# An attention and mixture-of-experts layer on eight cores: chunks 0 to 2 projected per weight piece, the last chunk's heads in four banks, and a few DMAs in another place

## The chip, the cores and the metric

One Trainium2 chip, eight cores. Each core runs the same program on one batch element of 2048 tokens and its own copy of the result; nothing is exchanged between them. The metric is the device time of the slowest core in microseconds. The kernel before took 1468.01 us in the median of three runs (1466.96 to 1473.92).

## The reference, cut to what matters

```python
mod = (silu(c) @ wmod).reshape(8, 6, 1, 1024)      # sa, ca, ga, sb, cb, gb
h = layernorm(x) * (1 + ca) + sa
q, k, v = h @ Wq.T, h @ Wk.T, h @ Wv.T             # 4 heads, 256 wide (v: 512)
g = log_sigmoid(h @ Wgk1.T @ Wgk2.T + b) / 32
# per head: S_t = diag(exp(g_t)) S_{t-1} + k_t v_t^T ;  o_t = q_t^T S_t
o = o * rsqrt(mean(o * o) + eps) * rms_w
x = x + ga * ((o * silu(h @ Wg.T)) @ Wout.T)       # ga, gb: clamped to |.| >= 0.25
h = layernorm(x) * (1 + cb) + sb
# router: the two best of 8 experts, gates normalized over the two
x = x + gb * sum_e gate_e * (gelu(h @ w1[e]) @ w2[e])    # hidden width 2048
```

x is (8, 2048, 1024) in float32, the weights are float32 in memory and are cast to bf16 on their way in.

## The kernel before, in words

**The attention stage** works on 16 chunks of 128 tokens. For a chunk it normalizes x (`stats1`, `normalize`), transposes it on TensorE (PE) and scales it into hT, and projects it with 16 products of 8 matmuls each (`project`, L624): two for queries and two for keys (weights wqk), four for values (wv), four for the gate (wg), the low-rank decay apart. Heads follow (`head`: two matmuls against the carried state Sb, one against the masked scores, two for the new state), then the gated result is transposed, scaled into ogT and multiplied with Wout in two halves of 16 matmuls (`out_half`). The residual row is stored as y, normalized again (`normalize2`, L1551) into a bf16 row, transposed into h2T and sent through the router. `top2`, `rank` and `positions` compute where each token's row goes in an expert-sorted table in memory, xrows, and POOL scatters the row there with two indirect DMAs (`scatter_rows`, L467). `normalize2(c)` writes one of two row buffers, so it waits until the scatter of chunk c-2 has landed.

**The expert stage** works through 39 slots of 128 gathered rows in two queues (an expert's w1 and w2 in bf16 fill wqk and wv, or wg and wo): first product, gelu on ScalarE (ACT), transposes, second product, gate, and an accumulating scatter into y. The first and last expert's weights are cast from float32 directly; those of the six others are cast into memory beforehand (`precast`, 72 pieces of 512 KB, six per loop step).

**Order.** Each engine executes its own list in order; semaphores join them. The lists are written out by hand. The start (chunks 0, 1 and 2) has a list of its own on each engine, then a loop runs over i = 3 to 14. In step i the engines do chunk i+1's projections, chunk i's heads, chunk i-1's output product and residual, and chunk i-2's rank and scatter. Chunk 15's heads and what remains of 14 and 15 stand behind the loop (the tail of the attention).

**At the start** the weights come over POOL's DMA queue: wmod for sa and ca (mst1, 8 x 512 KB), wqk, wv, wg (4 pieces of 1 MB each as landed). Chunks 0 and 1 are projected with each weight piece as it lands (`early_values`, `early_gate`), their heads follow in two groups among the gate products (`early_head`), and chunk 2 is projected after that from the whole weights. The rest of wmod (mst2, 8 x 768 KB) goes through three staging buffers inside wo, and Wout itself (4 pieces, `wout_piece`) can only be loaded when these are free. All of them stand in this part of POOL's list:

```python
g.wait_ge(t_m1, 8)
for k in range(8):
    if k >= 3:
        g.wait_ge(t_m2, k - 2)
    g.dma_start(out=mst2[k % 3]...)
g.wait_ge(t_g, 8); wout_piece(0)
g.wait_ge(t_o, 8); g.wait_ge(t_m2, 8)
for j in range(1, 4): wout_piece(j)
precast(0, 3)
```

and the loop's part of POOL is, in step i: the residual adds of chunk i-1, a wmod piece for gb, six precasts, and the scatter of chunk i-2. In step 3 the scatter of chunk 0 stands between the precasts and the scatter of chunk 1. The output's dump rows (two stores of 512 KB of zeros, L374) go out on SyncE's (SP's) queue right at the start. VectorE (DVE) does the state updates, gates, normalizations and evictions of hT, ogT and h2T; ACT the exponentials, value copies, SiLU, squares and roots.

## Time and profile before

| | |
|---|---|
| Median of three runs | 1468.01 us (1466.96 to 1473.92) |
| Profiled execution, span of its slowest core | 1450.8 us |
| Spans of all eight cores | 1414.2 to 1450.8 us |
| PE busy | 1258.2 us, 87% |
| DVE, ACT, POOL busy | 670.7, 436.3, 529.2 us |
| DMA | 192.7 MB, mean 133 GB/s |
| Chain that ended last | PE 72%, DMA 9%, DVE 9%, issue 6% |

The profiled execution is a separate one; what is recorded of it is the span from the first to the last instruction of each core, and the runs' times hold what lies around that too. A stage's start and end below are read from the span's zero on the slowest core (core 3). The mean granted clock is a share of TensorE's full 2.4 GHz, so 0.50 is its lower level of 1.2 GHz. The DMA share is the mean busy share of the core's 16 DMA engines.

### The profile page before, as it was taken

What the parts mean: (1) busy time and instruction counts of PE and PEld (TensorE: products, weight loads), DVE (VectorE), ACT (ScalarE), POOL (GpSimd) and SP (SyncE); (2) the same over time, 40 slices, a digit from 0 to 9 for tenths busy, and PEclk for the clock granted to TensorE, in tenths of its full rate; (3) what the DMA queues carried; (4) which work ended last, traced back from release to release, by engine and by line L of the source; (5) the groups of instructions that cost most, each with busy time, mean ns of one, the idle gap of its engine ahead of it and who ended that gap; (6) DMA issues with size and microseconds to landing.
All of it is one profiled execution on the core that took longest, in us unless ns stands there. A gap on an engine that the chain in (4) does not pass through costs nothing.

```text
span 1450.8 us, 23516 instructions; the slowest of 8 cores (1414.2 to 1450.8 us)
## 1 busy us (share of the span) xinstructions
PE 1258.2 (87%) x7554; PEld 615.6 (42%) x7554; DVE 670.7 (46%) x1744; ACT 436.3 (30%) x860; POOL 529.2 (36%) x566
## 2 busy tenths in 40 slices
PE   1677888499999999999972899999999998999996
PEld 1233433144444444444441444544443444444443
DVE  1334255366667766666656433323332333323331
ACT  1245332255555555455530111111111111111110
POOL 3000102022211112222202576666656665666651
PEclk9998898799999999999996899999998999999999
DMA  9996993748999998887698699528974886266222
GB/s 195 162 167 110 155 157 81 102 67 119 123 130 131 122 136 123 128 130 115 103 166 157 124 169 281 80 37 240 217 155 101 218 235 108 38 179 133 41 35 44
DMA packets 70518, 192.70 MB, mean 133 GB/s; under 512 B 41821, under 2 KB 42205, under 8 KB 59008
## 3 DMA queue, kind: packets, MB, share of 16 engines
q0 software_dynamic: 64640, 171.89, 68.9%
q1 hardware_dynamic: 5760, 19.31, 4.9%
q8 instruction: 66, 1.08, 0.3%
q14 instruction: 52, 0.43, 0.1%
HBM read 576.22 MB, written 76.09 MB: 450 GB/s over the span
## 4 chain that ended last, share of the span: by engine, by line
PE 72%; DMA 9%; DVE 9%; issue 6%; ACT 2%; POOL 1%; DVEq 1%; another core or an unknown queue 0%; ACTq 0%; POOLq 0%
PE R L1126 18%; PE R L624 16%; PE SB L1149 9%; PE SA L1149 9%; PE R L694 7%; PE T L588 4%; DMA mst<-wmod 4%; DMA xrows<-row,posi 3%; PE O L588 2%; DVE sg L1462 1%; DVE U L1452 1%; PE O L640 1%; DVE kd L1621 1%; DMA wo<-w2t 1%; DMA wv<-w2b,widx 1%
## 5 line engine op out<-in xcount | busy, mean ns | idle before, releaser
L1408 ACT ACTIVATE he<-R 128x512 bf16<-128x512 f32 x156 | 91.3, 597 | 549.1 <-PE R L1126 365.0
L467 POOL DMA_INDIRECT xrows<-row,posi x28 | 28.2, 1009 | 384.5 <-DVE posi L1603 341.2
L1126 PE MATMUL R<-wqk,hT 128*128 128x512 bf16 x672 | 161.7, 385 | 5.6 <-DVE hT L1477 3.3
L1126 PE MATMUL R<-wg,hT 128*128 128x512 bf16 x576 | 143.2, 390 | 6.1 <-issue 5.9
L1477 DVE TENSOR_SCALAR hT<-T,modc 128x128 bf16<-128x128 bf16 x424 | 111.5, 334 | 70.4 <-PE T L588 52.1
L1953 DVE SCALAR_TENSOR_TENSOR yb<-SA,gate,gbc 128x512 f32<-128x512 f32 x39 | 29.3, 750 | 232.8 <-PE SB L1149 147.4
L1149 PE MATMUL SA<-wv,heT 128*128 128x512 bf16 x336 | 127.6, 380 | 1.9 <-DVE heT L1946 1.5
L1149 PE MATMUL SB<-wv,heT 128*128 128x512 bf16 x336 | 127.4, 379 | 0.0
L624 PE MATMUL R<-wv,hT 128*128 128x512 bf16 x448 | 105.7, 384 | 21.9 <-DVE kd L1621 21.9
L694 PE MATMUL R<-wo,ogT 128*128 128x512 bf16 x496 | 117.1, 386 | 4.4 <-DVE ogT L1575 3.3
L1946 DVE COPY heT<-O 128x1024 bf16<-128x1024 bf16 x78 | 53.0, 689 | 136.6 <-remote 80.0
L1149 PE MATMUL SA<-wo,heT 128*128 128x512 bf16 x288 | 112.4, 390 | 3.9 <-DMA wo<-w2t 2.6
L1149 PE MATMUL SB<-wo,heT 128*128 128x512 bf16 x288 | 112.3, 390 | 2.4 <-issue 2.1
L624 PE MATMUL R<-wg,hT 128*128 128x512 bf16 x448 | 103.4, 379 | 0.0
L624 PE MATMUL R<-wqk,hT 128*128 128x512 bf16 x448 | 103.2, 383 | 0.0
L510 POOL DMA_INDIRECT wqk<-w1b,widx x80 | 79.4, 993 | 47.1 <-issue 17.5
L1126 PEld LDWEIGHTS R<-wqk,hT 128*128 128x128 bf16 x672 | 63.7, 99 | 75.1 <-issue 12.3
L577 POOL DMA_INDIRECT y<-yb,sidx x39 | 63.0, 1617 | 59.3 <-DVE yb L1953 21.0
L1126 PEld LDWEIGHTS R<-wg,hT 128*128 128x128 bf16 x576 | 55.3, 100 | 66.4 <-issue 15.1
L510 POOL DMA_INDIRECT wg<-w1b,widx x68 | 67.4, 991 | 35.0 <-issue 14.2
L1258 ACT ACTIVATE Sb<-U,ebl 128x512 bf16<-128x512 f32 x120 | 77.2, 713 | 0.2 <-DVE U L1448 0.2
L624 PEld LDWEIGHTS R<-wv,hT 128*128 128x128 bf16 x448 | 43.0, 99 | 69.7 <-issue 24.8
(313 smaller groups left out, 1954.6 us busy)
## 6 DMA issues: line engine op xcount, KB each, us to landing
w1b<-w1t POOLq DMA_DIRECT2D x48, 512.0 KB, 23.0
w2b<-w2m POOLq DMA_DIRECT2D x24, 512.0 KB, 15.4
xring<-x SPq DMA_DIRECT2D x18, 512.0 KB, 20.3
y<-xring SPq DMA_DIRECT2D x16, 512.0 KB, 7.6
mst<-wmod POOLq DMA_DIRECT2D x8, 768.0 KB, 13.4
mst<-wmod POOLq DMA_DIRECT2D x8, 512.0 KB, 26.0
wqk<-WqkT POOLq DMA_DIRECT2D x4, 1024.0 KB, 52.2
wv<-WvT POOLq DMA_DIRECT2D x4, 1024.0 KB, 76.2
```

Source lines behind the costliest of these rows:

```text
L510: g.indirect_dma_start(out=w1q[QUEUE[s]][:, j * 4096:(j + 1) * 4096], out_offset=None, in_=w1g_d, in_offset=bass.IndirectOffsetOnAxis(widx ...
L577: g.indirect_dma_start(out=y_d, out_offset=bass.IndirectOffsetOnAxis(sidx[:, s % 4:s % 4 + 1], 0), in_=yb[s % 4], in_offset=None, compute_ ...
L588: mm = pe.transpose(dst[:, k * 128:(k + 1) * 128], src[:, (k0 + k) * 128:(k0 + k + 1) * 128], identb)
L624: mm = pe.matmul(bank, h[:, k * 128:(k + 1) * 128], w[:, w0:w0 + 512], start=(k == 0), stop=(k == 7))
L694: mm = pe.matmul(bank, ogT[:, k * 128:(k + 1) * 128], wo[:, w0:w0 + 512], start=(k == 0), stop=(k == 15))
L1126: mm = pe.matmul(R[(4 * s + j) % 3], hT2[s % 2][:, k * 128:(k + 1) * 128], w1q[q][:, w0:w0 + 512], start=(k == 0), stop=(k == 7))
L1149: mm = pe.matmul(Y2[hf], heT[:, f * 128:(f + 1) * 128], w2q[q][:, w0:w0 + 512], start=(f == 0), stop=(f == 15))
L1258: act.activation(out=Sb[:, kb * 512:(kb + 1) * 512], in_=U[:, kb * 512:(kb + 1) * 512], func=AF.Copy, scale=ebl[:, G % 4 * 8 + kb:G % 4 * ...
L1408: act.activation(out=he[s % 2][:, j * 512:(j + 1) * 512], in_=R[(4 * s + j) % 3], func=AF.Gelu).then_inc(a_he, 1)
L1477: mm = ve.tensor_scalar(out=dst[:, k * 128:(k + 1) * 128], in0=src[:, k * 128:(k + 1) * 128], scalar1=col(c_scale, k), scalar2=col(c_bias, ...
L1946: ve.tensor_copy(out=heT[:, u * 1024:(u + 1) * 1024], in_=Th2[u]).then_inc(v_heT, 1)
L1953: ve.scalar_tensor_tensor(out=yb[s % 4][:, hf * 512:(hf + 1) * 512], in0=Y2[hf], scalar=gate[:, s % 4:s % 4 + 1], in1=gbc[:, hf * 512:(hf ...
```

## The change

- **Start.** Chunk 2 joins chunks 0 and 1: for each piece of wv and wg three products are made (`early_values(h, 2)`, `early_gate(h, 2)`), and chunk 2's two query products stand behind gate pieces 0 and 1. It is given buffers of its own (values in sg, gate in sgx, which lies in x slot 2). Chunk 3 is normalized and transposed among the gate products, into hTt, and projected while chunk 2's heads run. The early heads move behind all gate products and are interleaved with chunk 2's keys and chunk 3's values.
- **wmod and Wout.** mst2 gets a fourth buffer at wo's start. Each piece is summed by DVE (`mod_add`) and not in a PSUM bank. Loads 3 to 7 wait for less, and Wout piece 3 goes before 1 and 2.
- **SP.** x chunks 2 and 3 are loaded later in the start, x 2 is loaded twice, and the dump stores move behind the store of chunk 11.
- **Step 3 of the loop.** `scatter_rows(0)` ahead of the precasts; chunk 0's and 1's rows are transposed into the heads' banks, and ACT evicts their h2T; route and rank of chunk 0 use OB[0].
- **Tail.** Chunk 15's four heads go into four banks in a row; chunk 14's output product (half 0) stands behind them, the other half behind chunk 15's transposes; chunk 15's ogT goes into v. ACT evicts chunk 14's h2T.
- **Expert 0's w2.** Piece 2 is loaded between the scatters of chunks 14 and 15, piece 3 behind the first gathers.

The diff, cut to its core:

```diff
@@ sync
-                for c in range(1, 4):
-                    load_x(c, c)
-                sp.wait_ge(p_z, 1)
-                for t in range(2):
-                    sp.dma_start(out=y_d[N + t * 128:N + (t + 1) * 128, :], in_=gbc).then_inc(d_dump, 16)
+                load_x(1, 1)
+                sp.wait_ge(d_m1[5], 16)
+                load_x(2, 2)
+                sp.wait_ge(d_wqk[3], 16)
+                load_x(3, 3)
...
                 store_y(0)
+                sp.wait_ge(t_Tog, 6)
+                load_x(2, 2)
                 store_y(1)
...
+                    if c == 11:
+                        sp.wait_ge(p_z, 1)
+                        for t in range(4):
+                            sp.dma_start(out=y_d[N + t // 2 * 128:N + t // 2 * 128 + 128,
+                                                 t % 2 * 512:t % 2 * 512 + 512], in_=gbz).then_inc(d_dump, 16)
@@ gpsimd
                 for k in range(8):
-                    if k >= 3:
-                        g.wait_ge(t_m2, k - 2)
+                    if k == 3:
+                        g.wait_ge(t_g, 11)
+                    elif k > 3:
+                        g.wait_ge(t_m2, 5 if k == 7 else k - 3)
...
-                g.wait_ge(t_g, 8)
+                g.wait_ge(t_g, 12)
                 wout_piece(0)
+                g.wait_ge(t_m2, 7)
+                wout_piece(3)
                 g.wait_ge(t_o, 8)
                 g.wait_ge(t_m2, 8)
-                for j in range(1, 4):
-                    wout_piece(j)
+                wout_piece(1)
+                wout_piece(2)
...
                         gb_piece(i - 3)
+                    if i == 3:
+                        scatter_rows(0)
...
                     precast(3 + (i - 3) * 6, 9 + (i - 3) * 6)
...
-                    if i == 3:
-                        scatter_rows(0)
                     scatter_rows(Rr)
                 scatter_rows(13)
-                first_w2(0, (2, 3))
                 scatter_rows(14)
+                first_w2(0, (2,))
                 scatter_rows(15)
...
                 next_w1(0)
+                first_w2(0, (3,))
@@ tensor, start
                 early_values(0, 0)
                 early_values(0, 1)
+                early_values(0, 2)
...
-                for n in range(4):
-                    early_gate(n)
+                for h in range(NH):
+                    pe.wait_ge(d_wg[h], 16)
+                    early_gate(h, 0)
+                    if h == 3:
+                        pe.wait_ge(v_U, 8)
+                        mod2_piece(0, SB)
+                    early_gate(h, 1)
+                    early_gate(h, 2)
+                    if h == 0:
+                        pe.wait_ge(v_am, 2)
+                        project(OB[0], wqk, 0, hT).then_inc(t_q, 1)
+                    elif h == 1:
+                        pe.wait_ge(a_ebl, 3)
+                        project(OB[1], wqk, 1, hT).then_inc(t_q, 1)
+                        pe.wait_ge(v_xn, 4)
+                        pe.wait_ge(v_kdT, 2)
+                        transposes(T, xn, 8).then_inc(t_Tx, 1)
+                    elif h == 2:
+                        pe.wait_ge(v_hT, 4)
+                        pe.wait_ge(v_U, 7)
+                        low_rank(SA, hTt)
+                    else:
+                        pe.wait_ge(v_inner, 4)
+                        mod2_piece(1, SA)
+
+                pe.wait_ge(v_mod, 2)
                 early_head(0)
...
@@ tensor, step 3
+                        pe.wait_ge(v_xn2, 1)
+                        transposes(Th2[0], row[0], 8).then_inc(t_Th, 1)
...
+                    if i == 3:
+                        pe.wait_ge(a_h2T, 1)
+                        pe.wait_ge(d_rt, 16)
+                        route(OB[0][:, 0:8])
...
+                        transposes(Th2[1], row[1], 8).then_inc(t_Th, 1)
+                        rank(0, OB[0], 8)
+                    pe.wait_ge(v_am, G + 1)
                     gate_logits(R[2], innerT, 1)
@@ tensor, tail
                 scores(R[2])
+                pe.wait_ge(v_U, 8 * (NCH - 1))
+                for h in range(NH):
...
+                    attend(HB[h], am, v, h, True)
                 pe.wait_ge(v_ogT, 30)
                 pe.wait_ge(v_lg, 14)
                 out_half(0, R[0])
-                head(15, 0)
-                head(15, 1)
-                pe.wait_ge(v_m, 29)
-                out_half(1, R[0])
-                head(15, 2)
-                head(15, 3)
...
+                transposes(Th2[0], sg, 8, 8).then_inc(t_Tog, 1)
+                out_half(1, R[2])
...
+                out_part(0, R[0], 8, 16, (v[:, 0:1024], v[:, 1024:2048])).then_inc(t_out, 1)
+                out_part(1, SA, 0, 16, (v[:, 0:1024], v[:, 1024:2048])).then_inc(t_out, 1)
@@ scalar
+                def evict_h2(c):
...
+                    for k in range(8):
+                        mm = act.activation(out=h2T[:, k * 128:(k + 1) * 128],
+                                            in_=Th2[c][:, k * 128:(k + 1) * 128], func=AF.Identity,
+                                            scale=modc[:, 32 + k:33 + k], bias=modc[:, 24 + k:25 + k])
+                    mm.then_inc(a_h2T, 1)
@@ vector
+                def mod_add(k, bank):
...
+                        ve.tensor_tensor(out=modc[:, 16:40], in0=modc[:, 16:40], in1=bank[:, 0:24],
+                                         op=ALU.add).then_inc(v_mod, 1)
```

## Rows read from the trace of the kernel before

**Rows 1.** Spans and mean granted TensorE clock: the slowest core

```profile
core 3: 1450.8 us, clock 0.948
```

**Rows 2.** Windows: length, busy us of PE, PEld, DVE, ACT, POOL; PEclk, DMA share, GB/s

```profile
52.50:105.10 52.60, 40.01 (x225) 18.17 (x225) 16.81 (x29) 21.87 (x41) 0.00 (x0) 0.97 1.02 167
105.10:137.00 31.90, 24.49 (x103) 10.16 (x100) 9.38 (x14) 21.37 (x41) 0.00 (x0) 0.84 0.87 142
137.00:233.90 96.90, 81.87 (x598) 41.23 (x597) 44.83 (x82) 30.73 (x62) 6.25 (x12) 0.88 0.74 123
233.90:304.40 70.50, 42.96 (x270) 21.20 (x268) 34.45 (x98) 22.60 (x49) 8.61 (x11) 0.78 0.57 86
304.40:343.90 39.50, 38.22 (x249) 18.67 (x246) 27.63 (x68) 21.45 (x45) 7.94 (x11) 1.00 0.78 107
383.40:422.80 39.40, 38.12 (x245) 18.58 (x243) 27.62 (x68) 21.37 (x44) 8.02 (x11) 1.00 1.00 133
740.50:802.90 62.40, 23.86 (x147) 12.46 (x148) 39.27 (x149) 7.72 (x21) 14.47 (x16) 0.70 0.89 169
```

**Rows 3.** PE's waits, 234 to 304 us: total us, times, longest

```profile
PE R L624 <- DVE kd L1621: 21.7, 1, 21.7
PE O L676 <- DVE run L1594: 3.2, 1, 3.2
PE O L682 <- DVE maskb L1541: 2.4, 1, 2.4
```

**Rows 4.** Timeline of DVE in step 3: start, us, what

```profile
284.58 0.81 DVE L1551 TENSOR_SCALAR row<-xring,sm 128x1024 bf16<-128x1024 f32 x1 [21.81 <-DMA xrows<-row,posi]
```

**Rows 5.** Timeline of POOL in step 3: last precast, second scatter of chunk 0

```profile
248.12 0.49 POOL L447 DMA_DIRECT2D w2b<-w2m  x1
...
252.18 1.00 POOL L467 DMA_INDIRECT xrows<-row,posi  x1 [0.27 <-issue]
```

**Rows 6.** Timeline of PE, start and slot 0's second product

```profile
76.65 3.61 PE L624 MATMUL R<-wv,hTs 128*128 128x512 bf16 x16 [2.61 <-DMA wv<-WvT]
...
142.06 0.61 PE L588 MATMUL T<-consb,sg 128*128 128x128 bf16 x8
...
144.26 0.74 PE L597 MATMUL O<-siluc,mst 128*128 128x1 bf16 x24
...
822.67 0.38 PE L1149 MATMUL SA<-wv,heT 128*128 128x512 bf16 x1
```

**Rows 7.** PE's waits, 50 to 137 us

```profile
PE R L624 <- DMA wv<-WvT: 6.6, 3, 2.6
```

**Rows 8.** The Wg loads: first and last issue, time to landing

```profile
L399 POOL DMA_DIRECT2D wg<-WgT x4: 707/719/732, 11.6 to 13.1; - x4
...
DMA to landing us min/median/max: 90.5/98.7/107.3
```

**Rows 9.** PE's waits, 137 to 234 us

```profile
PE O L597 <- DMA mst<-wmod: 6.6, 3, 2.9
```

**Rows 10.** Timeline of ACT, a small and a 512-column ACTIVATE

```profile
254.84 0.20 ACT L1202 ACTIVATE ebl<-R 128x8 f32<-128x8 f32 x1
254.89 0.63 ACT L1224 ACTIVATE junk<-O 128x512 bf16<-128x512 f32 x1
```

**Rows 11.** Timeline of DVE, an h2T eviction of the tail

```profile
778.77 2.11 DVE L1477 TENSOR_SCALAR h2T<-T,modc 128x128 bf16<-128x128 bf16 x8
```

**Rows 12.** Timeline of DVE, last row normalized and last position

```profile
774.45 0.81 DVE L1551 TENSOR_SCALAR rowl<-xring,sm 128x1024 bf16<-128x1024 f32 x1 [0.79 <-ACT sm L1249]
...
785.55 0.17 DVE L1603 CAST posi<-sm 128x2 int32<-128x2 f32 x1 [0.17 <-DVE sm L1599]
```

**Rows 13.** Timeline of POOL: last scatter, first gather, a w1 piece

```profile
787.90 0.96 POOL L467 DMA_INDIRECT xrows<-rowl,posi  x1 [0.27 <-issue]
795.92 1.04 POOL L503 DMA_INDIRECT rg<-xrows,gidx  x1 [7.05 <-DMA xrows<-rowl,posi]
...
813.16 0.60 POOL L428 DMA_DIRECT2D wg<-w1t  x1
```

More of the change, by code:

```diff
@@ L243, in build_program @@
         d_m1 = [sem("d_m1%d" % k) for k in range(8)]
-        d_m2 = [sem("d_m2%d" % k) for k in range(3)]
+        d_m2 = [sem("d_m2%d" % k) for k in range(4)]
         d_gb = sem("d_gb")
@@ L701, in _ @@
                 pe.wait_ge(d_c, 64)
-                for c in range(3):
+                for c in range(2):
                     pe.wait_ge(v_xn, c + 1)
@@ new lines, in _ @@
+                pe.wait_ge(a_v, 15)
+                cumulate(R[1], gl, 1)
+                pe.wait_ge(a_em, 7)
+                chunk_decay(R[2], gl)
+                pe.wait_ge(a_v, 16)
+                mod2_piece(5, R[0])
+                pe.wait_ge(v_kdT, 3)
+                pe.wait_ge(v_mod, 6)
+                scores(R[0])
+                pe.wait_ge(a_em, 8)
+                project(R[1], wqk, 0, hTt).then_inc(t_q, 1)
+                head(2, 0)
+                pe.wait_ge(a_ebl, 4)
+                mod2_piece(6, R[2])
@@ L1269, in _ @@
                 act.preload_act_table_set("natural_log_exp_and_others")
-                for c in range(3):
+                for c in range(2):
                     rstd1(c)
@@ L1316, in _ @@
-                for h in range(NH):
+                act.preload_act_table_set("silu_and_others")
+                act.wait_ge(v_xn, 3)
+                for n in range(12):
+                    silu_gate(n, R[n % 3], sg3[n % 3], n // 3)
+                act.preload_act_table_set("natural_log_exp_and_others")
+                act.wait_ge(a_ebl, 2)
+                for h in range(NH):
+                    square(2 * h, OB[0], ss8[:, 2 * h:2 * h + 1])
+                    square(2 * h + 1, OB[1], ss8[:, 2 * h + 1:2 * h + 2])
+                    roots(2 * h + 2, rso8[:, 2 * h:2 * h + 2], ss8[:, 2 * h:2 * h + 2], 0)
+                    scaled_state(1, [h])
+                    if h < 2:
+                        softplus(6 + h, R[h], gl)
+                    elif h == 2:
+                        act.wait_ge(t_o, 2)
+                        act.wait_ge(t_st, 5)
+                        value_copy(12, R[1], v, 0)
@@ L1317, in _ @@
+                for h in range(1, NH):
                     act.wait_ge(t_o, 2 * h + 2)
                     act.wait_ge(t_st, 5 + h)
[L1319 to L1326 removed]
@@ L1639, in _ @@
                 chained(ve.tensor_copy(out=run, in_=eoff))
-                for c in range(3):
+                for c in range(2):
                     stats1(c)
@@ new lines, in _, with early_gated @@
+                ve.wait_ge(t_ebl, 3)
+                normalize(3)
+                for hf in range(2):
+                    decayed_q(4 + hf, OB[hf], qe, 4 + hf)
+                ve.wait_ge(t_Tx, 4)
+                evict_mod(hTt, T, 8, 0).then_inc(v_hT, 1)
+                inner(3, SA, innerT)
+                mod_add(0, SB)
+                mod_add(1, SA)
+                def early_gated(h):
+                    for c in range(2):
+                        gated_head(OB[c], sg3[c], rso8[:, 2 * h + c:2 * h + c + 1], h, h + 1, 3 * h + c + 1)
@@ L1729, in _ @@
+                gated(2, 3)
+                copy_kdT(3)
+                ve.wait_ge(v_mod, 8)
+                ve.tensor_scalar_add(modc[:, 32:40], modc[:, 32:40], 1.0)
+                evict_og1(0)
+                clamp(modc[:, 16:24], modc[:, 16:24])
+                ve.wait_ge(a_gl, 8)
+                spread(16, 0).then_inc(v_dga, 1)
+                evict_og1(1)
                 ve.wait_ge(t_ebl, 4)
                 normalize(4)
-                ve.wait_ge(v_gbc, 2)
-                for hf in range(2):
-                    add_out(0, hf, R[hf])
-                    residual(0, hf)
@@ L1736, in _ @@
-                stats2(0)
-                evict_og(1, 0)
-                evict_og(1, 1)
-                mask_scores(3)
-                for hf in range(2):
-                    add_out(1, hf, R[hf])
-                    residual(1, hf)
-                evict_og(2, 0)
-                evict_og(2, 1)
-                normalize2(0)
-                stats2(1)
+                ve.wait_ge(t_ga, 1)
+                ve.tensor_copy(out=gbc[:, 0:512], in_=R[1]).then_inc(v_gbc, 1)
+                spread(16, 1).then_inc(v_dga, 1)
@@ L1747, in _ @@
+                ve.wait_ge(t_ga, 2)
+                ve.tensor_copy(out=gbc[:, 512:1024], in_=R[0]).then_inc(v_gbc, 1)
                 ve.wait_ge(t_Tx, 5)
@@ L1749, in _ @@
                 evict_mod(hT, T, 8, 0).then_inc(v_hT, 1)
+                ve.wait_ge(v_gbc, 2)
+                add_out(0, 0, R[2])
+                residual(0, 0)
+                add_out(0, 1, R[1])
+                residual(0, 1)
+                evict_og(2, 0)
+                stats2(0)
+                add_out(1, 0, R[0])
+                residual(1, 0)
+                evict_og(2, 1)
+                normalize2(0)
+                add_out(1, 1, R[2])
+                residual(1, 1)
+                stats2(1)
                 for i in range(3, 15):
@@ L1924, in _ @@
                 ve.wait_ge(v_tab, 1)
-                for s in range(4):
-                    ve.wait_ge(d_y[s], 64)
+                ve.wait_ge(d_y[0], 64)
                 slot_columns(0)
```

596 lines of the change are left out of this document (276 added, 320 removed).

## The prediction

> **What bounds the kernel now.** I read the cores first, then the windows by stage, then TensorE's (PE's) waits in the stages that are longer than their work, and last the queues and engines that end those waits. The slowest core spans 1450.8 us [rows 1]; of two stages of the same loop, one takes 70.5 us and the next 39.5 us [rows 2]. The windows say where a change can pay. In the steady steps PE is busy 38.2 of 39.5 us at full clock: nothing to win. Four stretches are loose: 105 to 137 (24.5 of 31.9 us), 137 to 233.9 (81.9 of 96.9 us, clock 0.88), loop step 3 (43.0 of 70.5 us) and the tail of the attention (23.9 of 62.4 us) [rows 2]. From 52.5 to 105 the DMA share is 1.02 at 167 GB/s: the weights set the pace there, and PE has work for only 40.0 of 52.6 us [rows 2].
>
> In loop step 3 PE idles 27.5 us, of which 21.7 for the decayed keys and 5.6 for the rank of chunk 0 [rows 3]. The decayed keys are not the cause: VectorE (DVE) works in order and stands 21.81 us ahead of them at L1551, waiting for the scatter of chunk 0 [rows 4]. POOL issued the second DMA of that scatter at 252.18, right behind the six precasts of 512 KB of which the last went out at 248.12 [rows 5]; it landed only about 284.6. Its queue is served in order, so the scatter waited for 3 MB.
>
> **Part 1, three chunks per weight piece.** A matmul takes 0.215 us to the next (16 are 3.61, and the last one's 0.38 shows its end), a product of 8 of them 1.72, a transpose of 8 blocks 0.44 (0.61 with its end), a wmod piece 0.60 (0.74 with its end) [rows 6]. From the first value product at 76.65 to 105.1 there are 28.5 us: 8 products (13.8), 4.0 of waits for Wv pieces after the first (6.6 less 2.6) [rows 7], and 10.7 of the rest, chain waits included. The new order puts 26 products there and before the end of the gates (12 values, 12 gates, 2 of chunk 2's queries), plus two wmod pieces and a transpose and low rank (2.1): 26 x 1.72 + 10.7 + 2.1 = 57.5, so to 134.2. The two dump stores (1 MB) leave the front for the step of chunk 11, and x chunks 2 and 3 are put off; at 167 GB/s 1 MB is 6.3 us, and SP's loads cost less than POOL's casting ones, so I take 4 us off the arrival of the weights (bounds 0 and 9). PE ends this part at 130.2. The last gate piece lands at 13.1 + 107.3 = 120.4 now [rows 8], so some 116.4, and 3 products and two wmod pieces behind it give 123: PE, not DMA, is the later one.
>
> What is left to PE before the loop: 4 early heads (24 matmuls, 5.2), 14 products (24.1), 4 output products of 16 matmuls (13.8), 6 wmod pieces (3.6), 11 transposes (4.8), chunk 2's heads (4.3), the two f32 broadcasts (1.7), small ones (2.0): 59.5, to 189.7. Waits and slow clock come on top. Now they are 15.0 us idle in 137 to 233.9 [rows 2], 6.6 of them for wmod pieces [rows 9], and the same count for that stage (24 products, 4 output products and the small ones) gives 73.5 us at full clock where PE was busy 81.9: 8.4 us went to the lower clock level (1.2 GHz; the mean granted clock is 0.88 [rows 2]), which follows the idle stretches. With a fourth staging buffer, and loads that may start when 11 gate products are done, the 6.6 should go and the low clock behind it. I keep 13 (bounds 0 and 23): the loop starts at 202.7 instead of 233.9, **31.2 us** (bounds 21 and 44). Costs of nothing: four more value copies and four more SiLUs of ScalarE (some 0.6 each [rows 10]) lie beside 1.72 us products; the mod2 sums of DVE are adds of 24 columns.
>
> The check is POOL's queue. It carries five wmod pieces of 768 KB and four Wout pieces of 1 MB, 8.1 MB or 49 us at 167 GB/s, and 1.5 MB of x, 9 us. The queue ran empty near 133 before (share 0.87 of 31.9 us from 105.1 [rows 2]), now at some 129: done at 187. The last two Wout pieces are held by the wait for all eight wmod pieces; piece 7 is computed near 171, and 12.6 us later they are in, at 184 to 187. PE asks for the last at 202.7 less three output products and two transposes, 191.5. So it is covered, with 4 us to spare. SP gets a new wait (the sixth output transpose) ahead of loading x 2 again; y of chunk 1 is queued behind it, and chunk 2's residual on POOL waits for that load. It is issued near 200 and wanted near 207, just covered.
>
> **Part 2, loop step 3.** The scatter of chunk 0 goes ahead of the six precasts. Only 256 KB of wmod is in front, so it lands some 3 to 9 us after its issue; DVE asked 10.6 us after the issue (284.58 less 21.81, against 252.18 [rows 4, 5]). What is late next is nothing on that queue: the precasts (19 us) are done before the scatter of chunk 1 is issued at the step's end. The rank and the route go into OB[0] and OB[1], and h2T of chunks 0 and 1 is evicted by ScalarE in 8 ACTIVATEs of 128x128. No row has that shape; 128x8 takes 0.20 and 128x512 takes 0.63 [rows 10], so 1.6 to 5.0 us each; I take 2.4, near the small end by size. DVE's cost now is 2.11 [rows 11]. The Trainium skill ("ScalarE: Activation LUTs", What ACT_TABLE_LOAD costs and Rules for kernel authors) speaks against this part, and no run so far shows the shape: cheap elementwise work belongs on VectorE, and an ACTIVATE with two pointer operands comes, estimated from its figures, to some 0.39 us back to back, 3.1 us for eight. By the page the sum would be 0.7 us worse here and 0.7 in the tail.
>
> The step then is the steady 39.5, 1.0 for two routes, a rank and two transposes, and 3.5 of waits on the h2T and rank chain (bounds 0.5 and 9.5): 44 us instead of 70.5, **26.5 us** (bounds 20.5 and 29.5).
>
> **Part 3, the tail.** Before, the last normalize on DVE starts at 774.45, 33.9 us after the stage's start at 740.5, and the last position is written at 785.55 [rows 12]. In the new order PE does scores (0.4), 12 attend matmuls (2.6), four output products (13.8) and two transposes (0.9) almost in a row, 17.7, and waits 0.7 for the mask and 1.2 for DVE's first half of ogT and the first add: 19.6. The add, residual, two statistics and their sum, and two roots on ScalarE are seven short instructions, each 0.2 to 0.8 like those of [rows 10, 12], 4.9 with the hand-overs; the normalize starts at 24.5, 9.4 us earlier. The chain from there to the last position (11.1) is unchanged but for an h2T eviction that leaves it for ScalarE; I take nothing for that. The first gather went out at 795.92, 7 us behind the last scatter, issued at 787.90 for 0.96 us [rows 13]: w2 pieces 2 and 3 were still landing (share 0.89 over the stage [rows 2]). Piece 3 now goes behind the gathers, 6.3 us less in front; piece 2 stays in front of the last scatter, so both the chain and the queue move by some 9. **9.3 us** (bounds 3 and 13). The moved piece: it will be issued where a w1 piece is at 813.16 [rows 13], and is wanted 24 matmuls after 822.67 [rows 6], at 827.9: 14.7 us for a 1 MB load, 6.3 by rate. Covered.
>
> **The sum.** 31.2 + 26.5 + 9.3 = 67.0 us on the profiled execution: 1450.8 becomes 1383.8. The median of the runs, 1468.0, lies 17.2 above the span; I keep that: **1401 us**.
>
> **Rivals.**
> - The front is fed too late. The wait for eight wmod pieces holds two Wout pieces; five products each held by short waits move piece 7 to 180, or ScalarE (22 of 52.6 us busy before in 52 to 105, more now) drags. Price: the lower bound of part 1, 10 us, and 3 of part 2: 1414. For it: the bytes stay the same and have 31 us less; against: a share of 0.74 in 137 to 233.9 [rows 2] left 25 us of the queue empty.
> - The stall only moves. The front's bytes and the step's own 0.57 x 70.5 = 40 us of DMA work [rows 2] must now fit in 44 us, since the stall no longer drains the queue, and chunk 1's scatter may be the late one in step 4. Price: the 21.8 us once, 1423. Against: the share in steps 4 to 6 is 0.78 to 1.00 [rows 2] with no such wait.
> - Slower: if the queue never drains, the wait comes back in steps 3 to 6, where a share of 1.00 already stands in step 5 [rows 2]. Four times 21.8 is 87.2 against a gain of 67.0: 1488. It decides from the point where a step's precasts and loads take the queue longer than the 39.5 us step, 6.6 MB at 167 GB/s; six precasts and one x are 3.7 MB, and the rest are small packets.
> - The tail gives nothing: the first gather stays bound by the queue behind piece 2, or piece 3 needs over 14.7 us. 1410.
> - The change doesn't do what it says: the scatter moved ahead still follows three earlier precasts and the Wout pieces. These are issued near 172, 13 us of Wout and 10 of precasts, landed near 197, before the scatter at 212; this is in the second rival.
>
> **How the numbers follow.** Forecast (1384 to 1413) 0.69; late front 0.12; moved stall 0.09; tail 0.06; slower 0.02; about nothing 0.02. 1401 is the likeliest case. All three good bounds together lie 13, 3 and 4 us below it, 1381; on the other side the range takes in the late front, the tail and the moved stall one at a time, up to 1424, but not two of them together. Range 1381 to 1424. A measurement of this kernel tells about 0.5%, 7.3 us, from no change. Faster by more than that 0.96, within 0.02, slower 0.02.
>
> **What would show it.** Right: no DVE wait over 3 us on the row scatters at L1551's successor; step 3 at 42 to 47 us; the loop's first output product at 197 to 210 us; mod2 pieces never ended by DMA; the first gather some 46 us after chunk 15's scores, where it was 55.4. Wrong: PE waiting for Wout pieces ahead of the loop; a DMA wait of rows in step 4; PE's second product of slot 0 waiting for w2's last piece; ScalarE's h2T over 4 us.

## The result and the profile after

The changed kernel took 1439.2 us in the median of four executions (1423.2 to 1533.8), the kernel before 1471.0 beside it. Some executions of either kernel are disturbed on one half of the chip and are left out of every comparison: without them the ratio is 0.969, 95% interval 0.961 to 0.976. Forecast were 1401 us and a range of 1381 to 1424. Two later timings of the same kernel, with more executions, gave 0.964 (0.959 to 0.969) and 0.964 (0.960 to 0.969), and medians of 1417 and 1422 us: some 50 us faster, where 67 were forecast.

First the cores of the profiled execution. Cores 4 and 5 ran the front at a lower clock, cores 6 and 7 the end, so I read core 3, which before was the slowest.

```profile
core 3: 1413.7 us, clock 0.961
core 4: 1402.8 us, clock 0.938
...
core 7: 1426.9 us, clock 0.939
```

The windows of core 3 after; columns as in [rows 2].

```profile
73.50:109.80 36.30, 29.30 (x157) 13.45 (x158) 9.97 (x17) 15.28 (x28) 0.00 (x0) 0.95 1.01 169
109.80:138.80 29.00, 28.29 (x184) 13.56 (x185) 4.85 (x14) 10.45 (x17) 1.11 (x3) 0.95 0.79 138
138.80:211.40 72.60, 64.31 (x477) 32.59 (x478) 48.27 (x90) 34.61 (x76) 5.13 (x10) 0.95 0.89 142
211.40:262.20 50.80, 43.64 (x278) 21.40 (x277) 32.06 (x80) 26.71 (x63) 8.07 (x11) 0.90 0.83 148
262.20:301.70 39.50, 38.21 (x248) 18.68 (x245) 27.63 (x68) 21.45 (x45) 8.08 (x11) 1.00 0.77 112
697.00:755.10 58.10, 21.99 (x147) 11.71 (x148) 36.69 (x141) 10.52 (x29) 14.65 (x15) 0.70 0.89 166
```

VectorE in step 3 has no wait for the scatter left; its first normalize there waits for ScalarE, where [rows 4] had 21.81 us for the rows of chunk 0:

```profile
219.11 0.81 DVE L1579 TENSOR_SCALAR row<-xring,sm 128x1024 bf16<-128x1024 f32 x1 [2.72 <-ACT sm L1260]
```

The loop starts at 211.4 instead of 233.9, step 3 takes 50.8 us instead of 70.5, a steady step is still 39.5, and from chunk 15's scores to the first expert product it is 58.1 instead of 62.4. That makes 47.8 us by the first expert product (755.1 against 802.9), yet the span of this core fell by 37.1 only: its expert stage took 10.7 us more, at a time when the change has little left to do there.

One core of one execution is too thin for that, so the same marks were read from PE's timeline of every core that was not at a lower clock, in this and in all later profiled executions. Means over the cores, in us; "loop" is the start of step 3, "middle" steps 4 to 14, "tail" from chunk 15's scores to the first row gather, "rest" from there to the end, on the quicker half of the chip (which half that is differs from chip to chip; the last section has the difference). Means are good to some 0.5 us, as a few matmul records are missing from the traces:

| kernel | cores | loop | step 3 | middle | tail | first gather | rest |
|---|---|---|---|---|---|---|---|
| before | 8 | 231.8 | 68.4 | 438.7 | 55.5 | 794.3 | 623.9 |
| changed, first | 6 | 207.5 | 50.1 | 435.6 | 53.3 | 746.5 | - |
| changed, again | 6 | 207.2 | 50.3 | 436.2 | 53.5 | 747.3 | 629.2 |
| changed, third | 8 | 208.5 | 49.8 | 436.5 | 51.8 | 746.6 | 622.1 |

The first gather comes 47.0 to 47.8 us earlier every time, and the rest is as long as it was (622 to 629 against 624). The extra 10.7 us of core 3 are on the slower half, where cores 0 and 1 had 12.3 and 10.4 us more from the first gather on, and core 2 had 2.9 less. In the two later timings the time fell by 51 to 54 us, more than the first gather's 47 to 48, so on the slowest core too nothing of this size is left.

### The profile page after: what moved, and what is told of

Same layout as the page of the kernel before. It is cut to its first block, busy times and chain, and to the rows that moved or that the text cites. A ratio compares the mean times of both kernels' runs of the same rounds, so it can differ in the third digit from the quotient of the medians.

```text
span 1426.9 us, 23525 instructions; the slowest of 8 cores (1386.9 to 1426.9 us)
## 1 busy us (share of the span) xinstructions
PE 1278.7 (90%) x7553; PEld 622.9 (44%) x7553; DVE 667.0 (47%) x1727; ACT 439.7 (31%) x876; POOL 529.3 (37%) x566
## 4 chain that ended last, share of the span: by engine, by line
PE 66%; DMA 13%; DVE 9%; issue 6%; ACT 3%; POOL 2%; DVEq 1%; ACTq 0%; another core or an unknown queue 0%; POOLq 0%
PE R L1137 17%; PE R L644 15%; PE SA L1160 8%; PE SB L1160 8%; PE R L710 7%; DMA y<-yb,sidx 4%; PE T L609 3%; DMA wqk<-w1b,widx 3%; DMA mst<-wmod 2%; PE O L609 2%; DVE U L1480 1%; DMA wo<-WoutT 1%; DVE sg L1490 1%; DMA xrows<-rowl,posi 1%; PE O L660 1%
## 5 line engine op out<-in xcount | busy, mean ns | idle before, releaser
L1137 PE MATMUL R<-wg,hT 128*128 128x512 bf16 x576 | 146.8, 401 | 2.3 <-DMA wg<-w1b,widx 2.3
L1160 PE MATMUL SA<-wv,heT 128*128 128x512 bf16 x336 | 134.2, 399 | 5.0 <-DMA wv<-w2m,widx 3.6
L1160 PE MATMUL SB<-wv,heT 128*128 128x512 bf16 x336 | 134.2, 399 | 0.0
L1160 PE MATMUL SA<-wo,heT 128*128 128x512 bf16 x288 | 116.0, 403 | 2.5 <-DMA wo<-w2t 1.6
L1160 PE MATMUL SB<-wo,heT 128*128 128x512 bf16 x288 | 116.1, 403 | 0.0
L710 PE MATMUL R<-wo,ogT 128*128 128x512 bf16 x448 | 105.7, 385 | 1.1 <-DMA wo<-WoutT 1.1
L644 PE MATMUL R<-wv,hT 128*128 128x512 bf16 x416 | 96.3, 379 | 0.2 <-DVE kd L1663 0.2
L644 PE MATMUL R<-wg,hT 128*128 128x512 bf16 x416 | 96.3, 379 | 0.0
L1137 PEld LDWEIGHTS R<-wg,hT 128*128 128x128 bf16 x576 | 56.3, 102 | 64.5 <-issue 31.3
L710 PEld LDWEIGHTS R<-wo,ogT 128*128 128x128 bf16 x448 | 41.7, 99 | 52.3 <-issue 9.2
## 6 DMA issues: line engine op xcount, KB each, us to landing
wv<-WvT POOLq DMA_DIRECT2D x4, 1024.0 KB, 72.6
```

Of the source, the lines that this page charges most:

```text
L644: mm = pe.matmul(bank, h[:, k * 128:(k + 1) * 128], w[:, w0:w0 + 512], start=(k == 0), stop=(k == 7))
L710: mm = pe.matmul(bank, og[k // 8][:, k % 8 * 128:(k % 8 + 1) * 128], wo[:, w0:w0 + 512], start=(k == 0), stop=(k == 15))
L1137: mm = pe.matmul(R[(4 * s + j) % 3], hT2[s % 2][:, k * 128:(k + 1) * 128], w1q[q][:, w0:w0 + 512], start=(k == 0), stop=(k == 7))
L1160: mm = pe.matmul(Y2[hf], heT[:, f * 128:(f + 1) * 128], w2q[q][:, w0:w0 + 512], start=(f == 0), stop=(f == 15))
```

## The experiments

Each kernel was timed against the kernel before, on the same chip, in three or five rounds. Ratios have their 95% interval; the marks are means over cores as in the table above.

**The changed kernel again.** Theory A: the attention stages gave what can be had, and chance took some back in the first trace. No edit.

> The changed kernel itself, again, to learn how much one execution differs from the next. Theory A (the attention stages gave about 48 us on the slowest core of the trace, and the expert stage, which the change hardly touches, took back about 11 of them by chance): the first row gather goes out near 748 us of core 3's span every time, within 3 us, while the expert stage differs from execution to execution and from core to core by 10 us and more; time 1415 to 1435. Rival B (the expert stage is longer because of the change, by its new order of gathers): the expert stage of core 3 is again 8 to 12 us longer than the 648 us of before, and core 1's too. The sentence of the prediction that set the time 17.2 us above the span expects 17 us between the slowest span and the time; theory A expects under 3.

0.964 (0.959 to 0.969); executions of 1411.8 to 1420.0 us. The first gather is in the table's third line. The time lies 1.5 to 1.7 us above the slowest span in every execution, before and after, and not 17. The kernel before had slowest spans of 1460 to 1479 us here; the profiled one, 1450.8, was simply a quick one. Rival B falls on the quicker half of the chip: there the rest took 629.2 us with the new order of gathers, and 630.5 with the old order in the next run, on the same chip. On the slower half it is less clear: the two traces with the old order have 648 and 652 us there, those with the new order 654 to 664, most of them on other chips. What speaks against the rival there is the time: from the next run's kernel to this one it fell by 37 us (1454.7 to 1417.2), and the first gather came 36 us earlier (782.9 to 747.3).

**The scatter's place alone, on the kernel before.**

```diff
+                    if i == 3:
+                        scatter_rows(0)
                     precast(3 + (i - 3) * 6, 9 + (i - 3) * 6)
...
-                    if i == 3:
-                        scatter_rows(0)
```

> The kernel before with one edit: the scatter of chunk 0 goes ahead of the six precasts of loop step 3. Theory A: the 21.8 us wait of DVE on it goes, a wait under 3 us or none is left, and step 3 falls from 70.5 us to 49 to 53 (what was measured in the changed kernel is 50.8, with 7.1 us of waits on the h2T and rank chain and some 4 us at the lower clock): 17 to 21 us off the time. As predicted in the text on record: 44 us, 26.5 us off. Rival (the stall only moves): the scatter of chunk 1 or the weights of a later step make PE wait in step 4 or 5, under 8 us off.

0.990 (0.985 to 0.995). Step 3 fell from 68.4 to 47.5 us (core 3: 47.4), and DVE no longer waits for the scatter at all. PE's waits in that step, core 3 (line, ended by, total, times, longest):

```profile
PE O L676 <- DVE run L1594: 3.2, 1, 3.2
PE O L682 <- DVE maskb L1541: 2.4, 1, 2.4
PE T L588 <- DVE qeT L1630: 1.0, 1, 1.0
```

The 21.7 us of [rows 3] are gone, and the two waits of the rank chain, 3.2 and 2.4, stand as they did. Of the 20.9 us some 15 reached the time; in the trace the middle took 4 us more (443.1) and the tail 1, with single stalls that the profile puts to issue.

**The tail alone, on the kernel before**, run twice. The edit takes the whole of part 3 (four banks, output product 14 behind the heads, ScalarE's h2T, w2 pieces and gathers in the new order).

> The kernel before with the tail part alone: heads of chunk 15 in four banks, output product 14 behind them, ScalarE's h2T eviction, the last w2 pieces around the last scatter, all gathers ahead of the first w1 piece. Theory A: last position 35 to 36 us after the scores of chunk 15 (45.0 before), but the first gather 50 to 52 us after them (55.4 before), since the last scatter now stands 1 MB behind in POOL's queue: 3 to 6 us off. As predicted: 9.3 us off, first gather at 46.

> The tail part alone on the kernel before, a second time, since the first one's profiled execution was disturbed on six cores. Theory D: the first gather 50 to 53 us behind the scores where it was 53 to 60 (mean 55.5), and 1 to 4 us of that left in the time. As predicted 9.3 us; by the first timing 7, with an interval from 1 to 14.

0.995 (0.991 to 1.000) and 0.996 (0.991 to 1.001). The last scatter is issued 9 us earlier, as forecast, but the first gather comes only 4.4 us earlier (second run: 51.1 behind the scores, 55.5 before). By the time it is 6 to 7 us, and one of the two intervals still holds 1.

**w2 piece 2 behind the gathers, on the changed kernel.**

```diff
                 scatter_rows(14)
-                first_w2(0, (2,))
                 scatter_rows(15)
...
                 gather_rows(4)
+                first_w2(0, (2,))
```

> The changed kernel with w2 piece 2 issued behind the five row gathers instead of between the scatters of chunks 14 and 15. Theory A (the last scatter waits for that 1 MB): the 12.2 us between the last scatter's issue and the first gather fall to 5 to 7, the first gather goes out 44 to 46 us after the scores, piece 2 still lands before its matmuls: 5 to 7 us faster than the changed kernel. Rival (the scatter is late for its own sake, or for the w2 pieces 0 and 1 in front): the gap stays over 10 us, within 2 us of the changed kernel.

0.966 (0.962 to 0.970): no faster than the changed kernel, though the gather came as forecast, 45.3 us behind the scores, with 7.0 us between the last scatter's issue and the gather where it is 14 to 15. So the megabyte in front was the wait, and taking it away bought nothing that the times resolve: the rest grew, 632.9 against 629.2 us on the quicker half in the same session.

**Both queue orders later.** As above, and the second queue's w1 pieces go behind slot 2's gathered weights and w2 piece 3.

> The changed kernel with w2 piece 2 behind the row gathers (as in the run with piece 2 late) and with the w1 piece of the second queue, wanted only near 800, behind the gathers of slot 2's weights and w2 piece 3. Theory A (with piece 2 late the first gather came 5 to 6 us earlier, but PE gave 3 to 5 of it back in longer waits for the gathered w1 weights and for w2's last pieces, since POOL's queue is full there): the first gather stays at 43.5 to 47 us behind the scores, the waits for the gathered w1 weights and w2 together fall from 6 to 9 us to under 4, and it is 3 to 7 us faster than the changed kernel. Rival (the queue is simply full, every order moves the same bytes): the waits only change place, within 2 us of the run with piece 2 late.

0.966 (0.961 to 0.970). The tail is 44.4, the first gather 735.1, the rest 627.3. PE's waits in the first 60 us from the first gather, core 1 of this kernel:

```profile
PE T L608 <- DMA rg<-xrows,gidx: 13.6, 1, 13.6
PE R L1136 <- DMA wqk<-w1b,widx: 7.3, 1, 7.3
PE R L1136 <- DVE hT L1504: 3.3, 2, 2.5
```

and of the changed kernel (third):

```profile
PE T L609 <- DMA rg<-xrows,gidx: 22.4, 1, 22.4
PE R L1137 <- DVE hT L1505: 3.3, 2, 2.5
PE R L1137 <- DMA wqk<-w1b,widx: 1.1, 1, 1.1
```

Of 8.8 us less for the rows, 6.2 come back as a wait for slot 2's w1. Its gathers can go out only when PE has used slot 1's buffer; the first of them, in this kernel and in the changed one:

```profile
756.16 1.02 POOL L529 DMA_INDIRECT wqk<-w1b,widx  x1 [1.11 <-PE R L1136]
765.86 1.03 POOL L530 DMA_INDIRECT wqk<-w1b,widx  x1 [1.62 <-PE R L1137]
```

It goes out 9.7 us earlier, but PE starts on slot 2 only 3.6 us earlier (775.86 against 779.44 us): 19.7 us behind that gather instead of 13.6, with 3 MB of other weights issued just ahead of it instead of 2. The rival of the expectation holds.

**w2 pieces 2 and 3 both ahead of the last two scatters, on the changed kernel**, as the kernel before had them.

> The changed kernel with w2 pieces 2 and 3 both ahead of the last two scatters, as in the kernel before, everything else as changed. Theory D (the start of the expert stage is paced by the weights of slot 2, whose transfers begin when PE frees the buffers, so what the gather gains or loses is partly returned): the last scatter stands behind one more MB, the first gather comes 3 to 7 us later than in the changed kernel (55 to 59 us behind the scores), PE's wait for the gathered w1 weights shrinks, and the stretch from the first gather to the end gets 2 to 5 us shorter: 1 to 4 us slower in all. Rival (each us of the gather is a us of the time): 5 to 7 us slower.

0.967 (0.961 to 0.972). The tail is 57.9, the first gather 751.4, some 5 us later, and the rest is not shorter (623.6, on the quicker half): here each us counts, and theory D falls in this direction. That rests on the traces, from different chips; the ratios, 0.967 and 0.964, overlap. The changed kernel stands at the bend: later costs in full, earlier is handed on to the weights of slot 2.

**The scatter behind the precasts again, on the changed kernel.** The edit of the second experiment, reversed.

> The changed kernel with one edit undone: the scatter of chunk 0 goes behind the six precasts of loop step 3 again. Theory A (the wait follows from the place in POOL's queue alone): DVE waits some 15 to 22 us for it again, step 3 grows from 50 us to 65 to 71, as in the kernel before; 10 to 20 us slower than the changed kernel. Rival (in the changed kernel the queue is empty enough by then, or the heads that follow hide it): a wait under 8 us and less than 5 us slower.

0.980 (0.974 to 0.985), against 0.964 of the changed kernel. Step 3 takes 69.0 us again, and DVE waits:

```profile
DVE row L1579 <- DMA xrows<-row,posi: 19.2, 1, 19.2
```

The gather moves to 763.5, 17 us later. In step 3 the place in the queue is worth 19 us here and 21 on the kernel before: about the same with and without the rest of the change.

**x chunks 2 and 3 at the start, on the changed kernel.**

```diff
                 load_x(1, 1)
-                sp.wait_ge(d_m1[5], 16)
                 load_x(2, 2)
-                sp.wait_ge(d_wqk[3], 16)
                 load_x(3, 3)
```

> The changed kernel with x chunks 2 and 3 (1 MB) loaded at the start again instead of behind Wqk's pieces. The prediction: the front is bound by PE, not by the weights, once three chunks share a piece; the 4 us taken off the arrival of the weights belong to the first value product alone. If so, the first value product starts 3 to 6 us later (76 to 79 us on core 3, 73.5 in the changed kernel), PE waits that much more for Wv and Wqk pieces, and the loop starts 3 to 6 us later too, as everything behind is PE's own work. Rival (the PE has slack there, because the value products wait for ScalarE's copies anyway): the loop starts within 1.5 us of 205 to 211.

Only two executions could be compared, 1413.5 and 1414.0 us, too few for a ratio; the trace decides. Two other kernels that were timed beside it, on the same chip, have the front of the changed kernel (both queue orders later; the scatter behind the precasts again). The first value product on core 0 of the former and of this one:

```profile
70.54 3.62 PE L643 MATMUL R<-wv,hTs 128*128 128x512 bf16 x16
72.30 3.62 PE L642 MATMUL R<-wv,hTs 128*128 128x512 bf16 x16
```

With x early it starts at 72.3 to 74.5 us over the eight cores, mean 73.0; in the two others at 70.2 to 72.2, means 70.8 and 71.0. The loop starts at 207.8 in the mean, against 204.8 and 206.7, where single cores differ by 10 us. So putting those loads off gave 2 us at the first value product, not the 3 to 6 expected, and 1 to 3 at the loop's start, which the spread of the cores doesn't resolve; by the loop's start the rival's condition (within 1.5 us of 205 to 211) is met.

**The front alone, by difference:** the scatter and the tail on the kernel before.

> The kernel before with the scatter's place and the whole tail part, so everything of the change but part 1 (three chunks per weight piece). Theory A: the loop starts at 229 to 237 as before, step 3 takes 47 to 51, the first gather comes 50 to 53 us behind the scores of chunk 15, near 775 on core 3; 20 to 28 us faster than before, and the rest of the changed kernel's gain, 22 to 28 us, is part 1. As predicted: 35.8 us faster (26.5 and 9.3), part 1 31.2.

0.988 (0.983 to 0.992): 18 us. Part 1 is what is left, by the time 32 us, by the first gather 23 (769.5 against 746.5 to 747.3): 25 at the loop's start (232.9 against 207 to 208.5) and 3 in the middle (439.6 against 436), less 3 in step 3 (47.5 against 50) and some 3 in the tail (49.5 against 52 to 53). This sets one chip against others; on the same chip the kernel with x loaded early has its first gather at 742.5, 27 us earlier, and its two times are 29 to 30 us below this kernel's median of 1443.4. So part 1 is worth 23 to 32 us, and no closer than that.

**ScalarE's copies ahead of its softpluses, on the changed kernel.** On core 3 of the first trace ScalarE did this between the first and second group of copies (start, us, what, in brackets the idle time before and what ended it):

```profile
78.90 0.59 ACT L1218 CAST sg<-R 128x512 bf16<-128x512 f32 x1 [1.14 <-PE R L644]
86.67 0.60 ACT L1198 ACTIVATE ez<-O 128x512 f32<-128x512 f32 x1 [7.18 <-PE O L628]
87.36 0.72 ACT L1200 ACTIVATE gl<-ez,consf 128x512 bf16<-128x512 f32 x1
87.99 0.57 ACT L1218 CAST vs<-R 128x512 bf16<-128x512 f32 x1
```

and PE, from the same trace:

```profile
88.70 3.61 PE L644 MATMUL R<-wv,hTs 128*128 128x512 bf16 x16 [1.19 <-ACT vs L1218]
...
98.29 5.30 PE L644 MATMUL R<-wv,hTs 128*128 128x512 bf16 x16 [1.85 <-ACT vs L1218]
...
110.04 5.05 PE L644 MATMUL R<-wg,hTs 128*128 128x512 bf16 x16
```

ScalarE stands 7.18 us at a softplus while copies whose data PE finished from 82 us on queue behind it. PE then waits 1.19 and 1.85, and two groups of 16 matmuls take 5.30 and 5.05 us where 3.61 is the rule.

```diff
                 early_copies(0)
-                softplus(4, OB[1], gl)
                 early_copies(1)
+                softplus(4, OB[1], gl)
+                early_copies(2)
                 softplus(5, OB[1], gl)
...
-                early_copies(2)
```

> The changed kernel with ScalarE's value copies of heads 1 and 2 placed ahead of the two softpluses of chunk 2 that stood in front of them. Theory C (part 1 fell short because ScalarE works in order: it stands 7.2 us at a softplus that waits for PE's gate logits, with three copies queued behind it whose data is 6 us old, and PE then waits 1.2 and 1.8 us for banks): these two waits of 3.0 us fall under 0.6, the wait of PE for the softplus grows by at most 0.6, and the first early head comes 2 to 3 us earlier than the 134.8 to 138.8 us of the changed kernel; the loop starts 2 to 3 us earlier. Rival (the weights or the clock set the pace, so the copies are hidden anyway): the waits move to Wv or Wg pieces and the early heads start within 1 us of before.

0.962 (0.957 to 0.968). PE's waits from 73 to 112 us, core 1 of this kernel:

```profile
PE O L637 <- ACT kd L1208: 1.5, 1, 1.5
PE SA L670 <- DVE U L1476: 0.9, 1, 0.9
PE O L632 <- ACT gl L1200: 0.8, 1, 0.8
PE R L644 <- DMA wv<-WvT: 0.6, 1, 0.6
```

The waits for the copies, 3.0 us, are gone, and nothing took their place. Of the two slow groups of 16 matmuls the one behind the copies is back at full clock, the other, behind the waits for kd and U, is not; the same core:

```profile
92.98 3.61 PE L644 MATMUL R<-wv,hTs 128*128 128x512 bf16 x16
...
103.05 5.30 PE L644 MATMUL R<-wg,hTs 128*128 128x512 bf16 x16
```

The early heads start at 131.2 to 134.0 us (cores 0 to 2) instead of 135.2 to 139.1 in the changed kernel of the same session, the loop at 204.2 instead of 208.5: more than the 2 to 3 us expected, by the clock that comes back with the waits. Theory C holds for the front. In the time it doesn't show: the medians of this kernel and of the changed one are both 1422.3 us, and the first gather is 2 us earlier (744.5 against 746.6).

**h2T of chunks 0 and 1 on VectorE, on the changed kernel.**

> The changed kernel with h2T of chunks 0 and 1 evicted by VectorE (2.11 us each by the row of before) instead of ScalarE (2.90 us each in the changed kernel). The rule of the Trainium skill (ScalarE: Activation LUTs, Rules for kernel authors) says that this work belongs on VectorE; by the two rows it is 0.8 us a chunk. Theory A: loop step 3 goes from 49 to 51 us to 47.5 to 49.5, since ScalarE's second root no longer stands behind the eviction and the waits for h2T and the rank shrink; 0.5 to 2.5 us of step 3. Rival (DVE is the later engine in step 3, so what ScalarE is spared DVE pays): step 3 stays or grows by up to 2 us.

0.966 (0.962 to 0.970). The rows: 2.09 and 2.11 us on VectorE, 2.90 and 2.89 on ScalarE. But step 3 takes 51.0 us, not less than 49.8. PE waits in it, core 3:

```profile
PE O L660 <- DVE run L1624: 2.9, 1, 2.9
PE O L692 <- DVE h2T L1493: 2.2, 1, 2.2
```

The same two waits as with ScalarE, 2.8 and 2.1 in the changed kernel. The rival holds: VectorE is the later engine there, and pays what ScalarE is spared.

**All three edits, the same without VectorE's h2T, and their measure.**

> The changed kernel with all three edits: copies first, h2T of chunks 0 and 1 on VectorE, and the queue order of the run with w2 piece 2 behind the gathers and the second queue's w1 pieces behind slot 2's weights. If the parts add up: loop start 2 to 3 us earlier, step 3 up to 2 us shorter, the first gather near 732 to 738 us on undisturbed cores; the expert stage gives back the 5 us of the earlier gather, as in the runs with piece 2 late. 3 to 6 us faster than the changed kernel. If the tail's order does give something: up to 9.

> The changed kernel with the copies of heads 1 and 2 first and the queue order with w2 piece 2 behind the gathers and the second queue's w1 pieces later, but h2T of chunks 0 and 1 left on ScalarE. It separates the gain of the run with all three edits (some 5 us under the changed kernel): if the copies carry it, loop start 202 to 206 and 3 to 6 us faster than the changed kernel; if the queue order carries part of it, over 6; if it was VectorE's h2T, under 2.

> The changed kernel unaltered, on the same chip and between the same executions of the kernel before as the three edits of it, as their measure. Theory A: loop start at 202 to 212 us, first gather 740 to 750, 3.1 to 3.9 per cent under the kernel before; the stretch from the first gather to the end as long as in the kernel before, plus 2 to 6 us that the tail gives back.

All three: 0.960 (0.956 to 0.965), executions of 1413.1 to 1420.0 us. The changed kernel beside it: 0.964 (0.960 to 0.969), 1420.2 to 1423.2. In a later session, without VectorE's h2T: 0.959 (0.954 to 0.965), 1411.9 to 1423.7. Both start the loop at 203 us and have the first gather at 737. So the best version has the copies first and the later queue order; it seems to be some 5 us quicker than the changed kernel, but the intervals overlap. VectorE's h2T has no share in it. What of it is the queue order isn't resolved: with the copies alone the ratio was 0.962.

## Why the prediction was wrong in size

**What bounds the kernel** was right: each of the loose stretches was won back in part, and the scatter behind 3 MB was the wait (both scatter experiments).

**Part 1, 31.2 us.** Measured 22.5 on core 3 (211.4 against 233.9) and 24 in the means. The step that failed is the end of the front at 130.2; it came at 138.0 (PE's last part before the early heads starts at 137.35). From there to the loop I had 72.5 us and it took 72.6 to 73.4. The first value product came at 73.5, 3.2 us earlier, where I took 4; in the means of one and the same chip it is 4 to 6. The delayed loads of x are 2 of them; the dump stores were not tried alone. But 64.5 us passed from it to 138.0, where I had 57.5. The products were counted rightly; I put waits and small work at 12.8 us together, and they came to 19.8. The waits alone were 7.0, of which 3.0 for ScalarE's copies, and two groups at the lower clock cost 1.7 and 1.4 more. I had ScalarE's copies as costing nothing because each is shorter than a product; that holds for the engine's busy time, not for its order. ScalarE was busy 15.3 of 36.3 us there. With the copies first the loop starts at 204.2, so part 1 would come to 27.6 us in the means, of the 31.2 forecast.

**Part 2, 26.5 us.** Measured 18 to 20 (step 3 took 50.8 on core 3 and 50 in the means, where I had 44). The scatter's wait went entirely, the terms that failed are the waits behind it and the clock. PE's waits in step 3 after:

```profile
PE O L660 <- DVE run L1636: 2.8, 1, 2.8
PE O L692 <- ACT h2T L1302: 2.1, 1, 2.1
PE O L660 <- issue: 1.2, 1, 1.2
PE T L609 <- DVE qeT L1672: 1.0, 1, 1.0
```

These are 7.1 us; a steady step is idle for 1.3, so 5.9 come on top where I had 3.5. And PE was busy 43.6 us, at a mean clock of 0.90, where the steady work and the 1.0 of extra matmuls come to 39.2: 4.4 us went to the lower level behind the idle time. I priced that for the front and forgot it here, though [rows 2] show 0.78 for this step. The eviction on ScalarE took 2.90 us, not 2.4. The estimate from the Trainium skill ("ScalarE: Activation LUTs", What ACT_TABLE_LOAD costs and Rules for kernel authors), 3.1 us, was nearer. Its rule that such work belongs on VectorE held for the instruction and gave nothing for the step.

**Part 3, 9.3 us.** Measured 4.5 on core 3 and 2 to 4 in the means. PE's and DVE's half was right: the last normalize starts 26.0 us behind the scores (24.5 forecast) and the last position is written 35.6 behind them, forecast 45.0 less 9.4. The queue's half failed. POOL, core 3 after:

```profile
728.86 0.58 POOL L451 DMA_DIRECT2D wv<-w2t  x1
733.58 0.99 POOL L484 DMA_INDIRECT xrows<-rowl,posi  x1 [4.14 <-DVE posi L1645]
734.84 0.97 POOL L484 DMA_INDIRECT xrows<-rowl,posi  x1 [0.27 <-issue]
747.97 1.04 POOL L523 DMA_INDIRECT rg<-xrows,gidx  x1 [12.16 <-issue]
```

The gather stands 12.16 us behind the last scatter, where it was 7.05 [rows 13]. I counted that piece 3 left the front of the queue (6.3 us) and not that the scatter, being 10 us earlier, now follows piece 2 by 5 us, where both pieces had gone out 22 us ahead of it before. It is the very rule that I used for chunk 0: a scatter lands behind what was issued before it.

**The level.** I added 17.2 us to the span as what lies around it. The runs show 1.5 to 1.7; the rest was the profiled execution being quicker than most. The level came out right all the same, since the median times were the base. What remains is the sum: 67.0 forecast against 47 to 48 at the first gather, of which part 1 missed 7, part 2 some 8, part 3 some 7, and 2 to 3 us in the middle came on top, from which I had expected nothing and whose cause stays open. In the time it is 51 to 54 us, by the medians of the two later timings.

**The rivals.** The late front (1414) had two branches. The weights were not late: ahead of the loop PE waited 1.6 us for a Wout piece, a sign of being wrong that I had named, but too small to count, and for no wmod piece. The other branch, that ScalarE drags, did happen: 3.0 us of waits for its copies and the lower clock behind them, 4 us at the loop's start. So what the text on part 1 priced at nothing stood among its own rivals, with 0.12. The moved stall (1423) fell: PE waited for no rows in step 4. A tail that gives nothing (1410) was half right: the gather did stay bound by the queue behind piece 2. No case named was what happened alone, but three terms that were all too good, by a quarter, a third and two thirds; the range let only one of them fall at a time.

## What to carry to other kernels

An engine that works in order costs by what stands in front of an instruction, not by its busy share: where the order is rewritten, follow each short instruction that someone waits for back to the wait ahead of it. When a chain gets faster, ask again what is ahead of it in the queue it ends in, because it now arrives earlier. And put a price on the lower clock behind every idle stretch that is left, not only in the stretches where the gain is sought.

## What the runs showed of the hardware

PE stood in short stalls that the profile puts to issue, one matmul at a time. One group of them, core 3 of the first trace after:

```profile
887.31 0.22 PE L609 MATMUL T<-consb,rg 128*128 128x128 bf16 x1 [1.83 <-issue]
888.04 0.28 PE L609 MATMUL T<-consb,rg 128*128 128x128 bf16 x1 [0.52 <-issue]
...
892.40 0.27 PE L609 MATMUL T<-consb,rg 128*128 128x128 bf16 x1 [1.15 <-issue]
892.46 3.62 PE L1137 MATMUL R<-wqk,hT 128*128 128x512 bf16 x8
```

With one of 0.29 us just ahead of these rows, eight of them took 5.5 us, and the product behind ran at the lower clock, 3.62 us instead of 1.89. In the expert stage they add up to 9 to 32 us on each core of one half of the chip, and to at most 0.2 on the other half: cores 0 to 3 on the chip of the first traces, cores 4 to 7 on another one, whose core 1 had none and core 5 had 26. From the first gather on the kernel is 622 us long on the quicker half and 659 on the other (changed kernel, third), and 20 of these 37 us are the stalls themselves. What causes them was not tried. The half that has them holds the slowest core wherever nothing else slows a core, and core 3's expert stage, 10.7 us longer in the first trace after, had 24.3 us of them where before it had 16.9.
